# State additions moved in front of the sum of squares, the gate projection joined, routing gates normalised later, block homes found one group sooner

## The edit

In the gated-slot stage TensorE issues both halves of projection `g` before it waits for `w`, and VectorE makes the additions to S and R ahead of the sum of squares. In the route stage the four instructions on the combine weights are gone; the sum over all experts (`total`) is kept in a tile of its own, and four small instructions on 128x16 and 128x64 at the end of the shared-expert stage divide the picked weights. In the block stage `find_home(i + 1)` follows `x_copy(i + 1)`, `dest` has six places in place of three, the wait for it moves from POOL to ACT's copy of the result, so that a scatter of POOL waits for one count.

```diff
@@ abc_stage, tensor, step
                     project(H + 1, n, "v", group_next)
-                    project(H + 1, n, "g", group_next, range(1))
+                    project(H + 1, n, "g", group_next)
...
                 last.then_inc(c["p_r"], 1)
-                if nxt:
-                    project(H + 1, n, "g", group_next, range(1, KD))
@@ abc_stage, vector, step
-                dve.wait_ge(c["sq_out"], done(H))
-                nc.vector.tensor_reduce(ms[:, b, 0, :], sq[:], AX, ALU.add).then_inc(c["ss_out"], 1)
-
                 dve.wait_ge(c["p_r"], done(H))
...
                     nc.vector.tensor_tensor(R[:, b, :, :], r_new, R[:, b, :, :], ALU.add).then_inc(c["r_add"], 1)
+                dve.wait_ge(c["sq_out"], done(H))
+                nc.vector.tensor_reduce(ms[:, b, 0, :], sq[:], AX, ALU.add).then_inc(c["ss_out"], 1)
@@ route_stage, vector
-            linked(nc.vector.tensor_reduce(st[:, 2, :], work[:], AX, ALU.add))
-            linked(nc.vector.scalar_tensor_tensor(st[:, 3, :], st[:, 1, :], 1e-8, st[:, 2, :], ALU.mult, ALU.add))
-            linked(nc.vector.reciprocal(st[:, 4, :], st[:, 3, :]))
-            nc.vector.tensor_tensor(comb[:], work[:], over_e(st[:, 4, :]), ALU.mult)
             dve.wait_ge(p_owner, 1)
@@ shared_stage, vector
+            dve.wait_ge(gated, NT * TOPK)
+            nc.vector.tensor_reduce(share[:, 0, :], gates[:], AX, ALU.add).then_inc(shared_out, 1)
+            dve.wait_ge(shared_out, 1)
+            nc.vector.scalar_tensor_tensor(share[:, 1, :], total[:], 1e-8, share[:, 0, :], ALU.mult, ALU.add)\
+                .then_inc(shared_out, 1)
+            dve.wait_ge(shared_out, 2)
+            nc.vector.reciprocal(share[:, 2, :], share[:, 1, :]).then_inc(shared_out, 1)
+            dve.wait_ge(shared_out, 3)
+            nc.vector.tensor_tensor(gates[:], gates[:], share[:, 2, :].unsqueeze(2).broadcast_to([P, NT, TOPK]), ALU.mult)
             sum_up(NTC - 1)
@@ block_stage, gpsimd
             for i in range(NGRP):
-                pool.wait_ge(dest_out, i + 1)
@@ block_stage, scalar, y_copy
                 act.wait_ge(p_y, i + 1)
+                act.wait_ge(dest_out, i + 1)
@@ block_stage, vector, find_home
-                if i >= RING:
-                    dve.wait_ge(y_sent[i % RING], 64 * (i // RING))
-                nc.vector.tensor_tensor(dest[:, i % RING, :], order[:, s, :], xb[:, i % RING, :, D + TOPK], ALU.add)\
+                if i >= HOMES:
+                    dve.wait_ge(y_sent[i % RING], 64 * (i // RING - 1))
+                nc.vector.tensor_tensor(dest[:, i % HOMES, :], order[:, s, :], xb[:, i % RING, :, D + TOPK], ALU.add)\
                     .then_inc(dest_out, 1)
@@ block_stage, vector
             x_copy(0)
+            find_home(0)
             gated(0)
             for i in range(NGRP):
                 if i + 1 < NGRP:
                     x_copy(i + 1)
+                    find_home(i + 1)
...
-                find_home(i)
```

More of the change, by code:

```diff
@@ L1437, with route_stage @@
 HT = D // 2
-def route_stage(nc, xh, xl, ident, tri, ones, xn, s_hi, s_lo, slot, comb, ptop, place, ids, small, raw, wgu, A):
+def route_stage(nc, xh, xl, ident, tri, ones, xn, s_hi, s_lo, slot, comb, ptop, place, ids, total, small, raw, wgu, A):
     with ExitStack() as ctx:
@@ L1468, in route_stage @@
         work = comb
-        st = sb("st", [P, 5, NT])
+        peak = sb("peak", [P, NT])
         chosen = sb("chosen", [P, NT * E_], BF16)
@@ L1644, in _ @@
                                     ALU.not_equal).then_inc(chosen_out, 1)
-            linked(nc.vector.tensor_reduce(st[:, 0, :], logits[:], AX, ALU.max))
-            nc.vector.tensor_tensor(work[:], logits[:], over_e(st[:, 0, :]), ALU.subtract).then_inc(shifted, 1)
+            linked(nc.vector.tensor_reduce(peak[:], logits[:], AX, ALU.max))
+            nc.vector.tensor_tensor(work[:], logits[:], over_e(peak[:]), ALU.subtract).then_inc(shifted, 1)
             dve.wait_ge(p_count, 1)
@@ L1654, in _ @@
             dve.wait_ge(exp_l, 1)
-            linked(nc.vector.tensor_reduce(st[:, 1, :], work[:], AX, ALU.add))
+            linked(nc.vector.tensor_reduce(total[:], work[:], AX, ALU.add))
             dve.wait_ge(chosen_out, 1)
@@ L1696, in scatter_rows, with shared_stage @@
             .then_inc(sent, 16)
-def shared_stage(nc, X, xh, xl, xn, s_hi, s_lo, slot, comb, ptop, place, gates, xs, sent):
+def shared_stage(nc, X, xh, xl, xn, s_hi, s_lo, slot, comb, ptop, place, gates, total, xs, sent):
     with ExitStack() as ctx:
@@ L1712, in shared_stage @@
         picked = sb("picked", [P, 2, E_])
+        share = sb("share", [P, 3, NT])
         ps_g = ctx.enter_context(nc.psum_tensor("e_ps_g", [P, 2, TC], F32))
@@ L1718, in shared_stage @@
             sem(n) for n in ("p_g", "p_u", "p_down", "th_out", "hg_out", "h_out", "hi", "lo", "y_add"))
-        gated = sem("gated")
+        gated, shared_out = sem("gated"), sem("shared_out")
         block = ctx.enter_context(nc.Block())
@@ L1833, in block_stage @@
         above, order = sb("above", [P, 2, 4, TOPK]), sb("order", [P, 2, 4])
-        dest = sb("dest", [P, RING, 4], I32)
+        HOMES = 2 * RING
+        dest = sb("dest", [P, HOMES, 4], I32)
         ps_x = ctx.enter_context(nc.psum_tensor("m_ps_x", [P, 2, 2 * D], F32))
@@ L1871, in _ @@
                         pool.wait_ge(y_dve, i + 1)
-                    pool.indirect_dma_start(ys, bass.IndirectOffsetOnAxis(ap=dest[:, i % RING, j:j + 1], axis=0),
+                    pool.indirect_dma_start(ys, bass.IndirectOffsetOnAxis(ap=dest[:, i % HOMES, j:j + 1], axis=0),
                                             yb[:, i % RING, j // 2, j % 2, :], None).then_inc(y_sent[i % RING], 16)
@@ L2141, in program @@
                 slot, comb, ptop = bt("slot", [P, NT, E_]), bt("comb", [P, NT, E_]), bt("ptop", [P, NT, 8])
+                total = bt("total", [P, NT])
                 xh, xl = bt("xh2", [P, KD, B * T], F32R), bt("xl2", [P, KD, B * T], F32R)
@@ L2165, in program @@
                 norm_stage(nc, "n2", X, stats, ident, xh, xl, preload=(preload_route, 16 * 15), keep=xn)
-                route_stage(nc, xh, xl, ident, tri, ones, xn, s_hi, s_lo, slot, comb, ptop, place, ids, small, raw, wgu,
-                            A)
-                shared_stage(nc, X, xh, xl, xn, s_hi, s_lo, slot, comb, ptop, place, gates, xs, sent)
+                route_stage(nc, xh, xl, ident, tri, ones, xn, s_hi, s_lo, slot, comb, ptop, place, ids, total, small, raw,
+                            wgu, A)
+                shared_stage(nc, X, xh, xl, xn, s_hi, s_lo, slot, comb, ptop, place, gates, total, xs, sent)
             block_stage(nc, ident, wgu, xn, place, ids, own, sent, xs, ys, A)
```

## What the kernel has to compute

```python
# layer 1: gated slot attention, 16 heads, DK = M = 64, DV = 128
s  = clip(x @ Ws, -32, 32);  z = cumlogsumexp(s);  p = exp(s - z);  g = exp(z_before - z)
hk = hk * g + k ⊗ p;      ok = q * DK**-0.5 · hk      # state of keys per slot
pv = softmax(ok)
hv = hv * g + p ⊗ v;      o  = pv · hv                # state of values per slot
o  = o * rsqrt(mean(o*o) + eps) * g_norm * silu(x @ Wg)
y  = o @ Wo
# layer 4: mixture of 64 experts, top 4, with 2 shared experts
scores = softmax(logits);  top4 = top_k(logits + bias, 4)
share  = scores[top4] / (sum(scores[top4]) + 1e-8)
out    = sum_k share_k * expert_k(x) + shared experts
```

## Where the time went without the edit

| | |
|---|---|
| time, median of 3 runs | 2106.67 us (2106.55 to 2106.86) |
| the profiled execution's own time | 2105.88 us |
| its span, first to last instruction | 2104.1 us |
| TensorE busy in the span | 1841.9 us, 88% |
| VectorE busy | 1371.7 us, 65% |
| ScalarE, GpSimd busy | 847.8 us, 828.3 us (40%, 39%) |
| gated-slot steps, first to last `mix_m` (L680) | 51.2 to 946.7 us, TensorE busy 863.16 of 895.5 us, granted clock 1.00 |
| block stage's groups | 1866 to 2060 us, TensorE busy 175.94 us, POOL 122.76 of 194 us, granted clock 0.96 |

### Its profile

One profiled execution on the slowest core, in us unless ns is written; L12 is line 12 of the kernel. 1 busy time (PEld: TensorE's weight loads), 2 busy tenths in 40 slices (PEclk: granted clock), 3 DMA queues, 4 the chain that ended last, 5 costly groups with the idle time before them and its releaser, 6 DMA issues. The chain is left out here.

```text
span 2104.1 us, 39769 instructions
## 1 busy us (share of the span) xinstructions
PE 1841.9 (88%) x13586; PEld 1547.6 (74%) x13587; DVE 1371.7 (65%) x2986; ACT 847.8 (40%) x2008; POOL 828.3 (39%) x1165
## 2 busy tenths in 40 slices
PE   5999999999999999982699999999999967749990
PEld 3788788887888778871388888888888845647870
DVE  5766676667666677766766766666776647514445
ACT  3434443444433443431355555555555531213330
POOL 3332432333332432334443444444443324636661
PEclk9999999999999999995699999999999957969995
DMA  2100010000950000000110010010000051366655
GB/s 89 46 0 0 0 46 0 0 0 20 357 4 0 1 1 0 0 0 8 63 41 0 1 41 0 0 41 0 0 1 0 0 197 52 103 167 192 191 174 219
DMA packets 72760, 108.20 MB, mean 51 GB/s; under 512 B 24988, under 2 KB 53980, under 8 KB 72028
## 3 DMA queue, kind: packets, MB, share of 16 engines
q1 hardware_dynamic: 62300, 77.38, 12.7%
q0 software_dynamic: 9216, 25.44, 3.3%
q10 hardware_dynamic: 1152, 4.19, 0.5%
HBM read 62.17 MB, written 45.09 MB: 51 GB/s over the span
## 5 line engine op out<-in xcount | busy, mean ns | idle before, releaser
L1394 POOL TENSOR_TENSOR b_rot<-b_by_cos,b_by_sin 128x512 f32<-128x512 f32 x128 | 164.8, 1287 | 363.0 <-DVE b_by_sin L1296 359.3
L791 POOL TENSOR_TENSOR a_ms<-a_ms,a_esq 128x4 f32<-128x4 f32 x64 | 12.7, 199 | 469.4 <-DVE a_ms L691 469.4
L1872 POOL DMA_INDIRECT ys<-m_yb,m_dest x128 | 122.8, 959 | 85.1 <-issue 68.4
L680 DVE TENSOR_TENSOR a_mix_m<-a_ps_av,square_consts 128x512 f32<-128x512 f32 x64 | 44.3, 692 | 121.9 <-PE a_ps_av L432 121.9
L1254 ACT ACTIVATE b_prob<-b_sc,b_nmax 128x128 f32<-128x128 f32 x256 | 99.7, 391 | 52.6 <-DVE b_nmax L1338 52.6
L598 DVE RECIPROCAL a_rz<-a_ps_sz 128x256 f32<-128x256 f32 x64 | 112.5, 1758 | 3.4 <-PE a_ps_sz L344 3.4
L557 ACT ACTIVATE a_sq<-a_ps_og 128x512 f32<-128x512 f32 x64 | 38.2, 597 | 175.8 <-PE a_ps_og L452 160.4
L691 DVE TENSOR_REDUCE a_ms<-a_sq 128x4 f32<-128x512 f32 x64 | 43.9, 685 | 86.8 <-ACT a_sq L557 86.8
L1145 PE MATMUL b_ps_o<-b_pT,b_V 128*128 128x64 f32 x512 | 100.0, 278 | 0.0
L1145 PE MATMUL b_ps_o<-b_pT,b_Vs 128*128 128x64 f32 x512 | 96.6, 271 | 0.7 <-ACT b_pT L1227 0.7
L1308 DVE TENSOR_TENSOR b_oT_lo<-b_ps_o,b_oT_hi 128x512 fp32r<-128x512 f32 x64 | 44.3, 692 | 67.1 <-ACT b_oT_hi L1232 67.1
(11 more groups left out here) (344 smaller groups left out, 6321.6 us busy)
## 6 DMA issues: line engine op xcount, KB each, us to landing
xs<-a_zeros SPq DMA_DIRECT2D x32, 528.0 KB, 14.4
m_xb<-xs SPq DMA_DIRECT2D x32, 528.0 KB, 4.2
wgu_all<-wgu SPq DMA_DIRECT2D x4, 2048.0 KB, 14.3
m_wd<-wd SPq DMA_DIRECT2D x2, 2048.0 KB, 17.5
f_got<-ys SPq DMA_DIRECT2D x8, 512.0 KB, 14.3
f_got<-ys ACTq DMA_DIRECT2D x8, 512.0 KB, 14.3
X<-x SPq DMA_DIRECT2D x2, 1024.0 KB, 7.2
a_w_raw<-Wv SPq DMA_DIRECT2D x4, 512.0 KB, 6.4
```

Of the source, the lines that this page charges most:

```text
L680: nc.vector.tensor_tensor(pairs(mix_m[:, b, :, :]), ps_as, tri.unsqueeze(1).unsqueeze(1).broadcast_to([P, 2, 2, P]), ALU.mult).then_inc(c[ ...
L1394: nc.gpsimd.tensor_tensor(rot[:, i, :, :], by_cos[:, i, :, :], by_sin[:, i, :, :], ALU.add)\
L1872: pool.indirect_dma_start(ys, bass.IndirectOffsetOnAxis(ap=dest[:, i % RING, j:j + 1], axis=0), yb[:, i % RING, j // 2, j % 2, :], None).t ...
```

## A guess before measuring

TensorE's waits were taken to bound the gated-slot steps and block groups, the last engine the barriers between stages. Savings of 9.0 + 22.9 + 2.3 + 10.0 = 44.2 us from 2106.67 gave 2062.5 us, range 2055 to 2077.

## Measured

The kernel now needs 2.2% less time.

The kernel after takes 2058.16 us (median of 4 runs, 2055.90 to 2060.79) against 2106.61 us (4 runs, 2101.10 to 2106.86): the ratio is 0.9777, 95% interval 0.9757 to 0.9796. Forecast was 2062.5 us, in a range of 2055 to 2077. The profiled executions are 2105.88 and 2055.90 us, 50.0 apart. Cut at the same places in both traces, these 50.0 us lie as follows.

The account below looks back on a forecast made before the run.

Parts of the forecast that it names:

- What bounds the kernel: All stages: TensorE's waits count in gated-slot steps and block groups; between stages, the engine that ends last sets the time.
- Additions first: Gated-slot steps: `attn_m` comes 0.95 us sooner, `lp` to `turn` falls to 1.83, saving 9.0 us (4.3 to 11).
- Gate projection in one piece: Gated-slot steps: wait for `w` ahead of L410 and second run of `g` go, saving 22.9 us (17.4 to 25.4).
- The cover of `wT`: Gated-slot steps: without the second half of `g`, ACT's copy of `wT` still has 0.29 us of reserve, costing nothing.
- rival A: Gated-slot steps: L432 waits for `wT`, so the joined projection gives nothing; 2085 us, chance 0.08.
- The start of a run: `g` projection: first to second matmul takes 0.35 against 0.23; the skill's loss-free start would save 7 us less in all.
- Route and shared stage: `ids` starts about 0.05 us after the owner's transpose, saving 2.3 us; four small shared-expert instructions cost 0, without cover 1.0.
- Block stage: Homes found sooner let loads issue a group earlier; up projections go from 5.55 to 5.22 us apart, saving 10.0 us.
- the SP queue waiting for TensorE, not for `dest`: Block stage, profile after: expected sign of being right, beside up projections 5.2 us apart.
- B: Block stage: gap ahead of the turn is TensorE's reading of expert numbers, or POOL sets the period; 2072.5 us, chance 0.07.
- C: Gated-slot steps: addition to R delays the sum of squares, making `ms_pow`, `o_norm` and `turn` late; slower, 2137 us, chance 0.04.
- D: Both gains of the gated-slot steps fail, only route and a little block gain stay; within 4 us of before, chance 0.03.

Follow-up runs that it names:

- `v` split: Kernel after with the first chunk of the `v` projection (3 matmuls) moved ahead of the transposes of `o`: 2048.42 us, ratio 0.9728 to the kernel before.

## Afterwards

### Why the prediction was right

**What bounds the kernel.** Right in each stage. The waits of the earlier trace rows were on the path, and removing each moved the end. One reason given is misread: that weight loads start later than matmuls. In the trace of before the load of L410 starts with its matmul, 574.29 both; its wait is longer (0.43) because the load before it had ended sooner. To go by the distances between matmuls was right.

**Additions first, 9.0.** Mechanism right, point by point: the sum of squares stays at the square's end, `attn_m` ends before `lp`, `turn` at 1.83 in both step kinds, bound by the clip and `o_norm`. The size was too high: 0.105 us a loop step in place of 0.145, since "the edit is worth 1.90 - 1.83" left out that TensorE now waits at `turn`, and that what follows a wait is slower. The run of its own gave 3.0 us (interval 1.7 to 5.5), under the term's lower bound of 4.3. In the group-change steps themselves `attn_m` stayed late behind `low("g")` (15.71 before, 15.70 with this edit alone), which the term hadn't taken out; two periods further on, the one with `wo_high`, 0.5 us came off (14.01 to 13.53), as the upper bound had it.

**Gate projection in one piece, 22.9.** Mechanism right; the term was too small: 0.475 us a loop step in place of 0.37. The step "in all, 0.39 + 0.90 = 1.29 become 0.69 + 0.23 = 0.92" took the shorter of two waits and no cost of the restart behind it. The upper bound of 25.4 was passed by about 1 us. The two errors have in part one cause, with opposite signs, and together the terms gave 31.9 for a measured 33.8 us from first to last `mix_m`. That the sum came nearer than either term is luck: each left out what a wait does to the instructions behind it, and the one error took back some of the other.

**The cover of `wT`.** 0.29 forecast, 0.28 measured with the copy made late. This number decided between the forecast and rival A, and it came from four rows. (The copy in fact started 0.41 us behind the transposes, not 0.48.)

**The start of a run.** By the Trainium skill (TensorE: Matmul & The Clock Gate, section Architectural detail) a weight load can be pulled ahead of matmuls in flight, from which the prediction drew that a second run would cost nothing to start. The load is indeed early in this trace. Timeline of the weight loads of before, in the second run of `g` of the earlier trace rows:

```profile
575.59 0.19 PEld L327 LDWEIGHTS a_ps_og<-a_w_lo,a_xc_hi 128*128 128x128 f32 x1
```

It stands 0.24 us ahead of its matmul (575.83), and still that matmul is 0.35 behind the first. With `v` split the second run has its first distance of 0.32 in place of 0.23 too. So a new run costs about 0.1 us here although the load is early, and the step from the early load to "without loss" doesn't hold; what the 0.1 us are isn't shown.

**Route and shared stage.** 2.3 forecast, 2.33 in the two traces; the four small instructions cost nothing. No run has this edit alone.

**Block stage.** 10.0 forecast, 10.43 in the profile, 10.4 by the edit alone. One sign was wrong: "the SP queue waiting for TensorE, not for `dest`". It waits for `dest` as often as before, because `dest` of a group always follows its turn; what changed is how long ahead of the need. The reserve was given as "some 5 us" and is 9.

**The whole.** 44.2 us less forecast, 48.5 measured in the medians and 50.0 between the two traces. Of the 5.8 us by which the traces exceed the forecast, 1.9 lie in the gated-slot steps and 0.4 between the up projections. The other 3.5 lie in stretches that the change leaves alone: 1.5 ahead of the first `mix_m`, 1.0 in the two long stretches between the touched ones, 1.0 behind the last up projection. These aren't shown to be the change's, and no term of the forecast stands for them.

**Rivals.** A, B and C are each refuted by a run of its own, D by the result. C had its reserve where the forecast saw it (0.25 forecast, 0.24 measured).

### What to carry to other kernels

Cost a removed wait by the distances between the busy instructions on both sides of it, in every kind of step, and count what follows it too: here a wait of 0.3 us made the next group 0.02 to 0.06 us slower, and that moves with the wait. A queue that waits for a result says nothing about the path until the distance from release to need is compared with what the released work takes: before 4.3 us for a load of about that length, after 13.4. Before a covering piece of work is taken away, its reserve can be read from four rows (0.29 here, 0.28 measured), and measured by making the covered work late.

### What the runs showed of the hardware

TensorE's granted clock can fall in the middle of this kernel behind a wait of only 1 to 2 us, and not always. In the profiled execution of the last kernel (the kernel after with the low part of `g` later) two group changes have the same wait; the windows of 2 us are (PE, PEld, DVE, ACT, POOL busy with counts, then the granted clock, DMA share, GB/s)

```profile
250.00:252.00 2.00, 0.81 (x5) 0.61 (x6) 1.93 (x7) 0.97 (x3) 2.00 (x2) 1.00 0.00 0
252.00:254.00 2.00, 2.00 (x6) 1.57 (x7) 1.49 (x4) 0.96 (x3) 2.00 (x4) 0.55 0.02 4
254.00:256.00 2.00, 2.00 (x7) 1.56 (x6) 0.58 (x1) 0.59 (x1) 1.34 (x4) 0.60 0.00 0
...
470.00:472.00 2.00, 0.81 (x6) 0.50 (x5) 1.97 (x7) 0.72 (x2) 2.00 (x1) 1.00 0.00 0
472.00:474.00 2.00, 1.76 (x9) 1.43 (x8) 1.46 (x3) 1.35 (x4) 2.00 (x4) 1.00 0.00 0
```

TensorE was busy for 0.81 us of 2 in both, and waited 1.18 and 1.19 us for `o_norm`. Behind the first the clock went to about half, the lower of its two levels (1.2 GHz), for some 3.5 us, and the step took 16.64 us; behind the second it stayed at 2.4 GHz, and the step took 15.06. The same pairs of periods are found in the other profiled executions: at a group change 15.0 to 15.7 us without a drop and 16.6 to 17.1 with one, in the first period of the stage 12.2 to 12.7 or 14.2 to 14.5, and in the last 13.2 to 13.5 or 14.3 to 15.8. At a group change a drop costs 1.1 to 1.6 us against the other group changes of the same execution. A profiled execution has none to three of them in these five places: the kernel before has one at a group change, the kernel after one in the last period. That is the size of the 3 to 8 us by which runs of one kernel differ. In the four runs with the late `wT`, from 2070.37 to 2078.78 us, the mean granted clock falls from 0.941 to 0.936; but as only one execution of each kernel has a trace, it isn't shown that the drops make up most of it. What decides in which execution the clock falls stays open, and so does whether a kernel without these waits would be steadier: no run here got rid of them, since the wait follows ACT's cast of the weights.
